# Reordered operations: ScalarE in the convolution, TensorE in the routing, of a ConvNet block with a mixture of experts

## The edit

On ScalarE in the convolution, the operations of one iteration are put in another order. Before it was v's high half, z's high half (`ZD`), w's high half (`WR`), x's high half (every second iteration), `ZT16`, then the two scaled ReLUs. After it is v, w, z, the two ReLUs, `ZT16`, x. In the routing, TensorE multiplies the fourth list tile of the batch before after the counts of this batch, where it did so ahead of them. Operations, sizes and waits are the same, and each wait moves with its operation.

```diff
@@ scalar engine, convolution, lead(k, u)
+                g, on = gated(k, 9)
+                if on:
+                    act.wait_ge(s_wmm, g + 1)
+                    wait(act, s_omm, g - 1)
+                    act.activation(WR[0][:, o], wr_ps[:, 0:(CG + 1) * H], ACT.Copy).then_inc(s_wh, 1)
                 g, on = gated(k, 7)
                 if on:
                     act.wait_ge(s_clip, g + 1)
                     wait(act, s_wmm, g - 1)
                     wait(act, s_zc, g - 1)
                     act.activation(ZD[0][:, o].rearrange("p a b -> p (a b)"), zk[:, o], ACT.Copy).then_inc(s_zh, 1)
-                g, on = gated(k, 9)
+                g, on = gated(k, 6)
                 if on:
-                    act.wait_ge(s_wmm, g + 1)
-                    wait(act, s_omm, g - 1)
-                    act.activation(WR[0][:, o], wr_ps[:, 0:(CG + 1) * H], ACT.Copy).then_inc(s_wh, 1)
+                    for n, (a, b) in enumerate(PARTS_Z):
+                        act.wait_ge(s_zmm, 2 * g + n + 1)
+                        wait(act, s_zk, 2 * (g - 1) + n + 1)
+                        act.activation(zr[:, a:b], z_ps[:, a:b, 0:3 * UP], ACT.Relu, scale=0.2).then_inc(s_zr, 1)
+                g, on = gated(k, 8)
+                if on:
+                    act.wait_ge(s_zl, g + 1)
+                    wait(act, s_wmm, g - 1)
+                    act.activation(ZT16[:, s], Z16[:, s, :, 0:CG, MAIN:UP], ACT.Copy).then_inc(s_zt, 1)
                 if s == 0:
                     g, on = gated(k, 2)
                     if on:
                         act.wait_ge(s_xn, g // 2 + 1)
                         wait(act, s_vmm, g - 2)
                         act.activation(XD[0][:, 1 - u // 2], xn[:, 1 - u // 2], ACT.Copy).then_inc(s_xh, 1)
-                (ZT16 and the two ReLUs, as above)
@@ tensor engine, routing, iteration(b, blk, q, s)
                 turn(b + 2, s)
                 if not isinstance(b, int) or b:
-                    for i in range(TB):
+                    for i in range(TB - 1):
                         list_tile(pe, b - 1, blk, (q - 1) % QB, i)
                 pe.wait_ge(s_dd, step(b, "mk"))
 ...
                 m.then_inc(s_p, 1)
+                if not isinstance(b, int) or b:
+                    list_tile(pe, b - 1, blk, (q - 1) % QB, TB - 1)
                 gate(b + 2, s)
```

More of the change, by code:

```diff
@@ L317, in lead @@
                         act.activation(XD[0][:, 1 - u // 2], xn[:, 1 - u // 2], ACT.Copy).then_inc(s_xh, 1)
[L318 to L328, removed]
             over_groups(act, lead, boundary)
```

## The program it belongs to

```python
x = x + conv(_ln_c(x), bias, up_filter, down_filter)
# conv: y = up(x); y = where(y + bias >= 0, y, 0.2 * y) * sqrt(2); clip(+-256); down(y)
t = _to_tokens(x)                       # 8 * 4096 tokens of 512
t = t + moe(_ln_t(t), gate_w, gate_b, w1, w3, w2)
# moe: scores = sigmoid(t @ gate_w.T); the best 4 of 8 groups, the best 8 experts in them
#      pos = running count of each expert; tokens past CAP = 1024 are dropped
#      y = (silu(xb @ w1) * (xb @ w3)) @ w2, weighted and summed over the 8 experts
x = _from_tokens(t, x)
```

## Where the time went without the edit

| what | value |
|---|---|
| median time | 6711.87 us |
| the profiled execution: its time, its span | 6708.28 us, 6706.6 us |
| busy: PE, DVE, ACT, POOL | 5360.5, 4285.3, 3661.3, 4413.7 us |
| 1000 to 2000 us (convolution): DVE, POOL, PE busy | 833.10, 779.73, 790.49 us; granted clock 0.99 |
| 3000 to 3170 us (its last image): DVE, POOL busy | 128.20, 163.59 us of 170 us |
| 3500 to 3700 us (routing): DVE, PE, POOL busy | 152.78, 118.56, 74.52 us; granted clock 0.69 |
| routing, one batch: scores start, scores of the next start | 3499.82 us, 3533.61 us |
| the same batch: third list tile's products end, the mask of choices written | 3515.20 us, 3516.38 us |

### One profiled run, no edit

One profiled execution on the slowest core, in us unless ns is written; L12 is line 12 of the kernel. 1 busy time (PEld: TensorE's weight loads), 2 busy tenths in 40 slices (PEclk: granted clock), 3 DMA queues, 4 the chain that ended last, 5 costly groups with the idle time before them and its releaser, 6 DMA issues. The chain is left out here.

```text
span 6706.6 us, 176323 instructions
## 1 busy us (share of the span) xinstructions
PE 5360.5 (80%) x61952; PEld 3728.2 (56%) x61953; DVE 4285.3 (64%) x8406; ACT 3661.3 (55%) x5995; POOL 4413.7 (66%) x3124
## 2 busy tenths in 40 slices
PE   2777877777777787788855555579999999999984
PEld 2666666666666666667755555434444444444444
DVE  6888888888888888877777777623333333333331
ACT  2666666666666666667755665534444444444431
POOL 3777777777777777789833333356666666666641
PEclk9999999999999999999966666689999999999997
DMA  6232323232222232222232222199999999999978
GB/s 136 80 88 80 89 78 90 78 90 83 84 82 86 80 89 78 77 67 71 77 117 99 98 98 94 72 211 214 213 214 215 216 215 216 218 217 217 213 146 332
DMA packets 1130400, 891.41 MB, mean 133 GB/s; under 512 B 848946, under 2 KB 915634, under 8 KB 1130292
## 3 DMA queue, kind: packets, MB, share of 16 engines
q1 hardware_dynamic: 1006368, 574.90, 31.3%
q0 software_dynamic: 122304, 314.64, 21.3%
q10 hardware_dynamic: 1620, 0.64, 0.1%
HBM read 382.47 MB, written 440.40 MB: 123 GB/s over the span
## 5 line engine op out<-in xcount | busy, mean ns | idle before, releaser
L247 POOL TENSOR_TENSOR z<-z_leaky,z 128x1242 f16<-128x1242 f32 x512 | 1263.4, 2468 | 626.1 <-ACT z L306 626.1
L306 ACT ACTIVATE z<-z_leaky 128x1242 f16<-128x1242 f32 x512 | 634.6, 1239 | 1053.4 <-DVE z_leaky L404 1043.2
L1353 POOL DMA_INDIRECT tokens<-e_y,e_scatter_ids x512 | 803.4, 1569 | 501.2 <-ACT e_y L1399 384.1
L442 PE MATMUL z_ps<-c_up_cols_hi,v_hi 128*128 128x138 f16 (+1 forms) x5120 | 940.6, 229 | 0.0
L442 PE MATMUL z_ps<-c_up_cols_lo,v_hi 128*128 128x138 f16 (+1 forms) x5120 | 927.9, 223 | 0.0
L442 PE MATMUL z_ps<-c_up_cols_hi,v_lo 128*128 128x138 f16 (+1 forms) x5120 | 927.7, 224 | 0.0
L429 DVE SCALAR_TENSOR_TENSOR z_leaky<-z_ps,z_relu 128x828 f32<-128x828 f32 (+1 forms) x1024 | 770.6, 794 | 44.9 <-ACT z_relu L328 42.5
L1454 PE MATMUL e_h_ps<-e_xt_hi,e_w_hi 128*128 128x512 f16 x2048 | 776.9, 379 | 16.7 <-DMA e_xt_lo<-e_rows 16.7
L1454 PE MATMUL e_h_ps<-e_xt_lo,e_w_hi 128*128 128x512 f16 x2048 | 776.9, 379 | 0.0
L1454 PE MATMUL e_h_ps<-e_xt_hi,e_w_lo 128*128 128x512 f16 x2048 | 776.7, 379 | 0.0
L442 PE MATMUL w_ps<-c_down_main_hi,z 128*128 128x64 f16 x8192 | 447.3, 194 | 396.6 <-DVE w_lo L420 381.4
(11 more groups left out here) (227 smaller groups left out, 16021.4 us busy)
## 6 DMA issues: line engine op xcount, KB each, us to landing
e_w_f<-w_dram SPq DMA_DIRECT2D x192, 512.0 KB, 4.9
normed_rows<-zeros SPq DMA_DIRECT2D x132, 576.0 KB, 4.8
tokens<-zeros SPq DMA_DIRECT2D x132, 512.0 KB, 4.7
x_ring<-x_dram SPq DMA_DIRECT2D x128, 512.0 KB, 4.1
out_dram<-out_sb SPq DMA_DIRECT2D x512, 128.0 KB, 2.0
normed_rows<-r_rows SPq DMA_DIRECT2D x28, 1152.0 KB, 4.3
r_xs<-out_dram SPq DMA_DIRECT2D x31, 1024.0 KB, 5.2
tokens<-r_xt SPq DMA_DIRECT2D x28, 1024.0 KB, 6.5
```

The costliest lines, as they stand in the source:

```text
L247: pool.tensor_tensor(ZD[1][:, o].rearrange("p a b -> p (a b)"), zk[:, o], ZD[0][:, o].rearrange("p a b -> p (a b)"), ALU.subtract).then_in ...
L306: act.activation(ZD[0][:, o].rearrange("p a b -> p (a b)"), zk[:, o], ACT.Copy).then_inc(s_zh, 1)
L442: return pe.matmul(dst, a, b, start=first, stop=False, skip_group_check=True)
L1353: pool.indirect_dma_start(xtok, bass.IndirectOffsetOnAxis(ap=scatter_ids[:, s, t:t + 1], axis=0), yb[:, s, t], None, compute_op=ALU.add).t ...
```

## Measured

Run time went down by 9.6%.

The kernel after takes 6066.01 us (median of 4 runs, 6063.65 to 6073.39), the kernel before, run beside it, 6708.29 us. The ratio is 0.9043, 95% interval 0.9032 to 0.9055: 642 us, 9.6% less, where 460 us were forecast.

A forecast was written before the change was run, and what follows sets the result against it. The prediction took VectorE, with one hole per group, to set the convolution's pace, and VectorE's wait for the counts to cost the routing time. It summed 6712 - 270 (convolution) - 190 (routing) = 6252 us, predicting 6250, between 6160 and 6390 us.

The forecast's parts named there:

- the hole and its cause: Convolution: VectorE idles 0.82 us per group awaiting w's high half, which ScalarE could write in its 1.79 us idle time.
- that is the ceiling: Convolution: the holes ahead of w's low half, 389 us over 457 groups, were taken as the most to gain.
- the two times per group, 6.15 and 5.55 us: Convolution: 448 groups were expected to fall from 6.15 to about 5.55 us, 0.6 us each, 270 us.
- 5.1 to 5.3: Convolution: GpSimd needs about 5.1 to 5.3 us per group, so not all of the 389 us comes.
- the 0.8 us per group: Convolution: TensorE has only about 0.8 us of idle time per group, a further limit on the gain.
- gains almost nothing: Convolution, last image: GpSimd is already busy 163.59 of 170 us, so its 64 groups hardly gain.
- the routing: Routing: moving the counts ahead removes VectorE's 7.15 us wait in 27 batches, 193 us; 190 us taken.
- this 7: Routing: 7 us taken per batch, since the loop left over is about 25.5 us against 33.8.
- The slower end: Convolution: TensorE's w product about 1 us after the clip delays z, some 0.6 us per group, +270 us; about 6790 us.

## Review

### Why the direction was right and the size too small

**The main cause.** The convolution's pace was set by a ring across two engines, which one position in ScalarE's program closed. ScalarE wrote w's high half behind z's; z's waited for VectorE's clip; VectorE's next operations waited for w's. By the starts of one iteration of the kernel before: clip to z high 1.32 us, to w high 1.15, to w low 0.66, to the statistics 0.84, to the leaky ReLU 0.65, to the next clip 1.53, together 6.15 us. With w ahead of z the ring is open, and GpSimd, the next engine, sets the pace at 5.22 us per group. The swap alone, with the rest of ScalarE's order as before, gives 6070.2 us, the kernel after's 6066.0 within the spread; with z put back ahead of w and all the rest of the new order kept the kernel takes 6568.2 us, and its convolution 3210.3 us of 3222.3.

**Right: the hole and its cause.** That w could be written in ScalarE's idle time ahead of z, and that VectorE's hole of 0.82 us then closes, is what the trace after shows: no idle time ahead of w's low half, and of 1.79 us ahead of z's high half 0.40 us left.

**Wrong: "that is the ceiling".** The prediction took the 389 us of waits that the profile books to w's low half as the most that the convolution could give. It gave 510 us between its first and last output, and 514 us by time. A wait list under one operation is no ceiling for a ring. Idle time was booked elsewhere too (51.1 us ahead of the statistics, 0.50 us in one iteration of four): over four iterations the holes sum to 3.92 us, 0.98 per group. A wait also cost a little more than its booked idle time: from the start of the output sum to the start of w's low half it was 1.22 us in one iteration and is 0.33 in one of after, 0.89 less where 0.82 were booked. The clip gave nothing: its median fell from 1.29 to 1.14 us over the kernel, but its mean rose from 1.29 to 1.37. What bounds a ring that is opened is the next engine's work, not the holes.

**Wrong: the two times per group, 6.15 and 5.55 us.** The step of the prediction that failed is this term of its sum: 448 groups, each 0.6 us shorter, 270 us. The 6.15 us were one iteration. The loop is unrolled by four, and four in a row, clip to clip, took 1504.17 to 1529.54 us, 6.34 each. The 5.55 us were a guess above GpSimd's 5.1 to 5.3 us of work; the measured time is 5.22, GpSimd's operations end to end. So it is 448 groups x (6.34 - 5.22) = 502 us where the sum had 448 x 0.60 = 270 (from the first clip to the 448th 491 us went, the changes of image included). GpSimd as the new limit was named rightly. With its subtraction of the mean done twice the new kernel takes 354 us more, the old one 10. VectorE is not the limit: with w ahead of z and the ReLUs back behind x it idles 264.6 us for them in place of 43.9, and the kernel takes the same time, 6070.2 us. TensorE had more room than the 0.8 us per group that the prediction gave it: it was busy 790.49 of 1000 us, which leaves about 1.3 us of a group, and 0.77 us was one of its waits.

That 5.1 to 5.3 held is in part luck. By the trace of before GpSimd's work was 5.07 us per group (10.13 from one pair's operations without their gaps). After, its mask product takes 0.91 us in place of 0.47 in every group, held by VectorE's clip, and x's low half takes 1.15 in place of 1.73 in every pair: two changes of opposite sign that nobody forecast.

**Wrong: the last image "gains almost nothing".** GpSimd was busy 163.59 of 170 us there, and still a pair of groups went from 11.0 us (3150.23 to 3161.20, low half of z to low half of z) to 10.43 (2651.80 to 2662.23). The idle 0.20 us of the pair went, and its own operations became 0.3 us shorter in sum (two of those on x take 1.28 us where they took 1.85 and 1.90; the mask product takes 0.91 twice where it took 0.47). 32 pairs at 0.54 us are 17 us.

**Partly right: the routing.** Taking the counts ahead of the last list tile removed VectorE's wait of 7.15 us in every batch, as forecast, but a batch went from 937.0 / 28 = 33.5 us to 806.8 / 28 = 28.8 us: 4.7 us where 7 were taken, 130 us where 190 were. The second term that failed is this 7: the left-over loop was worked out as about 25.5 us from durations of the old trace, and they didn't hold. In the mean of 25 batches in a row, from the start of the tokens' high half on ScalarE to the start of the scores it was 9.72 us and is 3.21: 6.5 of the 7.15 us came through, and then the scores follow ScalarE's own work at once. From the start of the scores to the variance on VectorE it was 19.06 us and is 20.78, 1.7 more. Together that is 4.8 us.

Of the 1.7 us the longest piece is the sum of scores and bias on VectorE, in 15 of the 28 batches 2.03 us for 0.41. It now falls on a 4.07 us operation of GpSimd on the tokens' low half, and ends 0.28 us behind it. Before, that operation fell on VectorE's comparison of slots, which took 2.93 us and takes 0.42 now: one such meeting went with the wait and another came. In six batches, each the first of a block of four, VectorE also has a new wait of about 2 us (12.1 us in all) for the list tile that was moved back; and in 16 it waits up to 3.1 us for the scores (45.6 us in all, 1.2 before), a sign that the loop through ScalarE sets the pace of the batch. That such meetings cost time, and not the loop's length for another reason, is shown by GpSimd doing the low half twice: 101 us more, 3.6 per batch, though nothing on the path waits for its result. In the mean of the 15 batches in which the sum is hit, from the sum to the variance it is 18.61 us where it was 15.39. Counted from start to start, the sum has 1.6 us of that, the comparisons 1.0 and the small operations between them 0.6; they now run beside GpSimd's next operations.

**The slower end** (6790 us) had one condition: that TensorE's w product comes about 1 us after the clip. It did not: in two iterations in a row w's high half started 1.05 and 0.54 us before z's, and z's idle time fell to 0.40 us and to nothing. ScalarE did wait for the product at times, 104.3 us in 242 groups of the kernel after and 1.5 us at the longest, but as GpSimd had hardly a gap in those groups, it cost nothing that the runs show.

### What to carry to other kernels

Where engines run a software pipeline in fixed order, look for an operation that is ready but stands behind one that waits for another engine, and follow who waits for it: if the path comes back to the start, the length of that ring is the period, and one swap can open it. Then forecast from two numbers, the mean period over a whole unrolled loop and the gap-free work of the next engine (6.34 and 5.07 us by the trace of before, 5.22 measured), rather than from the sum of the waits. When a wait goes, check which operations of VectorE will now overlap GpSimd's: their durations are not constants.

### What the runs showed of the hardware

**A blocked VectorE operation shows as a long one.** VectorE's clip (float32, 128x1242) takes between 0.743 and 2.001 us in the kernel after, with the same shape each time. In two groups in a row of the kernel after, the clip starts at 1503.69 and GpSimd's low half of z ends at 1504.92; the clip ends at 1505.59, 0.67 us later. The next starts at 1509.29, GpSimd's operation ends at 1509.66, and the clip at 1510.32, 0.66 us later. The shortest clip takes 0.743 us in all, so a held one seems to do nothing until GpSimd is through. The other way round, GpSimd's product with the corner mask, which started during the clip, takes 0.91 us in place of 0.47, ending 0.31 us behind it. The profile books all of this as busy time. So two engines can both look full, and only a run that changes the work of one tells which of them sets the pace.

**Which operations are held.** The leaky ReLU on VectorE, one input of which is in PSUM, takes 1.49 to 1.52 us for both parts in the timelines read of the kernels before and after. The sum of scores and bias, with both inputs in SBUF, goes from 0.41 to 2.03 us. The Trainium skill, "SBUF — State Buffer", section "Who interferes with whom", says that a VectorE instruction with two SBUF inputs contends with a GpSimd instruction that reads SBUF, that `tensor_scalar` in a two-port mode contends too, and that whichever issues first keeps the shared pair of ports for its whole instruction while the other fully blocks. The traces agree as to which operations are long, with the durations above; whether the clip runs in a two-port mode they don't show.

**The clock.** In the routing stage TensorE's granted clock, of levels 1.2 and 2.4 GHz, is on average 0.69 of full speed before (937 us, PE busy 544.04 us) and 0.76 after (807 us, 480.46 us). The same products take less time in the denser loop. VectorE waits for TensorE only in the six batches that begin a block, so little of the gain can be the clock's; that wasn't tested.
